# Spare identity products in TensorE's waits around the transpositions of a two-layer graph network

## The diff under test

The helper `spare` writes products of the identity with itself into columns 0 to 127 of a PSUM bank that is free at that time. They are put at four places of TensorE's queue: 4 after `project(0)`, 5 after `neighbours(2)`, 2 between the transpositions of units 0 and 1, and 10 ahead of those of unit 2. Three waits are added, for the identity, for VectorE's having read bank `P_y[0]` (`y_ready`), and for ScalarE's having read the bank that `P_conv2[0]` shares with the turned residual (`x1T_ready`). No other engine's queue is changed.

```diff
+            def spare(free, n):
+
+                for _ in range(n):
+                    pe.matmul(free[:, 0:128], ident[:, :], ident[:, :], start=True, stop=True)
+
...
             neighbours(0)
             project(0)
+            pe.wait_ge(ident_ready, 1)
+            spare(P_z[3], 4)
             neighbours(1)
             degrees(*graphs(2)[0])
             degrees(*graphs(2)[1])
             project(1)
             neighbours(2)
+            pe.wait_ge(y_ready, 1)
+            spare(P_y[0], 5)
             residual(0)
             project(2)
             hidden_state(0)
+            spare(P_y[0], 2)
             hidden_state(1)
             conv1(0)
             messages(0)
...
             conv2_parts(0, 0, 6)
             features(0)
             conv2_parts(0, 6, 8)
+            pe.wait_ge(x1T_ready, 1)
+            spare(P_conv2[0], 10)
             hidden_state(2)
             conv2_parts(0, 9, 11)
             distances(0)
```

## What the kernel has to compute

```python
def reference(x, adj, ...):
    h = relu(layernorm(x))                       # x: 32 graphs x 256 nodes x 128
    x = x + L0(h, adj, W, a)                     # graph attention: softmax over neighbours, elu
    h = relu(layernorm(x))
    x = x + L1(h, adj, ...)
    return x

def L1(x, mask, ...):
    xc = transpose(x, (0, 2, 1))
    h = relu(bn(conv1d(xc, conv1_w)))            # one tap
    h = bn(conv1d(h, conv2_w, pad 8))            # 17 taps
    x_conv = transpose(relu(h + xc))
    s = x @ w_se.T + b_se
    A = exp(-squared_distances(s)) * mask
    x_nmp = A @ relu(x @ w_msg.T + b_msg)
    r, z, n = gates(concat(x_conv, x_nmp) @ w_ih.T + b_ih, x @ w_hh.T + b_hh)   # a GRU cell
    return (1 - z) * n + z * x
```

## Baseline

| what | value |
|---|---|
| time, median of 3 runs | 93.0 us (92.92 to 93.42) |
| span of the profiled execution | 90.8 us on the slowest core (core 3), 87.4 to 90.8 us over the cores |
| busy on core 3 | PE 64.5 us, DVE 58.8, ACT 41.5, POOL 39.5 |
| chain that ended last | PE 41%, DVE 18%, issue 15%, DMA 11% |
| mean granted TensorE clock | 0.958 on core 3, 0.858 (core 6) to 0.958 over the cores |

### One profiled run, no edit

One profiled execution on the slowest core, in us unless ns is written; L12 is line 12 of the kernel. 1 busy time (PEld: TensorE's weight loads), 2 busy tenths in 40 slices (PEclk: granted clock), 3 DMA queues, 4 the chain that ended last, 5 costly groups with the idle time before them and its releaser, 6 DMA issues.

```text
span 90.8 us, 1601 instructions; the slowest of 8 cores (87.4 to 90.8 us)
## 1 busy us (share of the span) xinstructions
PE 64.5 (71%) x374; PEld 59.0 (65%) x374; DVE 58.8 (65%) x176; ACT 41.5 (46%) x98; POOL 39.5 (44%) x76
## 2 busy tenths in 40 slices
PE   0012487297819679999079999549999999999800
PEld 0010475297619569989078999548989999989600
DVE  2320791789997997589915628994778682463760
ACT  0006121677488573972425807563747402083430
POOL 5139177188969940669900553970310000013000
PEclk9999999999999999999955599999999999999998
DMA  0959999510000000000000000000000000300003
GB/s 7 152 72 163 309 274 339 212 71 0 0 4 0 0 0 7 4 0 0 0 0 0 0 0 0 7 0 0 0 0 0 7 0 0 110 6 0 4 4 116
DMA packets 2601, 4.24 MB, mean 47 GB/s; under 512 B 288, under 2 KB 1568, under 8 KB 2592
## 3 DMA queue, kind: packets, MB, share of 16 engines
q1 hardware_dynamic: 2592, 4.14, 16.7%
HBM read 3.62 MB, written 0.52 MB: 46 GB/s over the span
## 4 chain that ended last, share of the span: by engine, by line
PE 41%; DVE 18%; issue 15%; DMA 11%; SPq 5%; ACT 4%; DVEq 1%; POOL 1%; ACTq 0%; POOLq 0%
DMA adjT_sb<-adjT 11%; PE bank L539 6%; PE bank L664 6%; PE bank L541 6%; PE bank L540 6%; PE bank L666 5%; PE bank L665 5%; DVE n L1069 5%; PE bank L584 3%; DVE affL L1198 2%; PE bank L685 2%; DVE y L1125 2%; SPq L342 1%; DVE feat L1183 1%; ACT h0H L814 1%
## 5 line engine op out<-in xcount | busy, mean ns | idle before, releaser
L664 PE MATMUL bank<-diffH,w2H 128*128 128x256 f32 x34 | 10.6, 313 | 0.0
L665 PE MATMUL bank<-diffL,w2H 128*128 128x256 f32 x34 | 10.3, 303 | 0.0
L666 PE MATMUL bank<-diffH,w2L 128*128 128x256 f32 x34 | 10.3, 302 | 0.0
L489 POOL TENSOR_TENSOR x<-hT,zT 128x512 f32<-128x512 f32 x2 | 2.6, 1300 | 15.1 <-ACT zT L796 15.1
L463 POOL TENSOR_TENSOR w2L<-w_raw,w2H 128x512 fp32r<-128x512 f32 (+1 forms) x6 | 7.7, 1313 | 0.0
L1069 DVE TENSOR_SCALAR n<-x,mv,rstd 128x128 f32<-128x128 f32 x8 | 7.4, 972 | 0.5 <-POOL rstd L404 0.4
L664 PEld LDWEIGHTS bank<-diffH,w2H 128*128 128x128 f32 x34 | 7.3, 214 | 0.0
L665 PEld LDWEIGHTS bank<-diffL,w2H 128*128 128x128 f32 x34 | 7.3, 213 | 0.0
L666 PEld LDWEIGHTS bank<-diffH,w2L 128*128 128x128 f32 x34 | 7.1, 210 | 0.0
L483 POOL TENSOR_TENSOR aff<-aff,adjT_sb 128x512 f32<-128x512 f32 x2 | 2.6, 1286 | 9.7 <-ACT aff L913 9.7
L404 POOL TENSOR_TENSOR rstd<-var,minus_half 128x2 f32<-128x2 f32 (+1 forms) x6 | 4.9, 823 | 2.8 <-DVE var L1063 2.0
(11 more groups left out here) (165 smaller groups left out, 237.8 us busy)
## 6 DMA issues: line engine op xcount, KB each, us to landing
adjT_sb<-adjT SPq DMA_DIRECT2D x4, 256.0 KB, 8.6
w_raw<-conv SPq DMA_DIRECT2D x1, 576.0 KB, 10.8
w_raw<-conv SPq DMA_DIRECT2D x1, 512.0 KB, 10.2
out<-c SPq DMA_DIRECT2D x4, 128.0 KB, 1.8
ih_raw<-ih SPq DMA_DIRECT2D x1, 384.0 KB, 10.6
x_sb<-x SPq DMA_DIRECT2D x2, 128.0 KB, 2.8
x_sb<-x SPq DMA_DIRECT2D x1, 256.0 KB, 7.6
hh_raw<-hh SPq DMA_DIRECT2D x1, 192.0 KB, 9.6
```

Of the source, the lines that this page charges most:

```text
L664: pe.matmul(result, w2H[:, k, :], mH[:, :, window], start=first, stop=False)
L665: pe.matmul(result, w2H[:, k, :], mL[:, :, window], start=False, stop=False)
L666: end = pe.matmul(result, w2L[:, k, :], mH[:, :, window], start=False, stop=last)
```

## Expected

It took the kernel to be bound in turn by VectorE's normalisation and by TensorE, which then works without a break. From 93.0 us it took 2.0 us (clock kept up) and 0.4 us (earlier products): 90.6 us, range 88.6 to 93.2 us.

## Timing with the edit

New time over old: 0.974, so faster.

| what | before | after |
|---|---|---|
| time, median of 4 runs | 92.96 us (92.73 to 93.42) | 90.38 us (90.06 to 91.59) |
| ratio | | 0.974, 95% interval 0.9691 to 0.9789 |
| span of the profiled execution, slowest core | 90.8 us (core 3) | 88.8 us (core 0) |
| spans over the cores | 87.4 to 90.8 us | 85.4 to 88.8 us |
| mean granted TensorE clock over the cores | 0.858 to 0.958 | 0.941 to 0.980 |

A forecast was written before the change was run, and what follows sets the result against it.

The forecast's parts named there:

- the two terms of the forecast: 2.0 us kept from holding the clock up in the last wait, and 0.4 us from the earlier spare products.
- The change adds work only to waits: Spare products go where TensorE waits 1.93, 2.38 and 2.83 us, so they were to add work only there.
- 3.2 us saved at pair 1's messages, 2.0 us kept: Behind the last wait, 6.4 us of work takes 3.2 us if the clock stays up; 2.0 us kept after losses.
- The discount for TensorE's next wait: Some of the 3.2 us is lost where TensorE next waits for VectorE's features; part of the cut to 2.0 us.
- Cores that still see a fall: Some of the 3.2 us is lost in cores whose clock still falls; part of the cut to 2.0 us.
- 0.4 us from the earlier groups: Earlier spare products may raise the clock before the first convolutions, where TensorE mostly waits for others: 0.4 us more.
- A slower kernel: The whole kernel slower by over 0.5%, given a chance of 0.12.

## Review

### Why the prediction was right, and where its terms were off

It forecast 90.6 us from 93.0 us, a gain of 2.4 us; measured were 90.38 us from 92.96 us, a gain of 2.6 us (ratio 0.974, 0.9691 to 0.9789). That the two lie so close is partly luck. In a second comparison the same kernel took 91.53 us (89.75 to 92.61) against 92.61 us, a gain of 1.1 us, and the two terms of the forecast were each off, as said below.

**The main cause.** Before the change TensorE waited 2.3 to 3.0 us for VectorE's normalisation of pair 1's input, and on all eight cores its granted clock fell to 0.50 in that wait or within 1.6 us after it. The work behind the wait then ran at that clock, on the path. With the ten spare products in the wait no core lost the clock there, and the stretch from the transpositions of pair 1's input to those of its residual shrank from 32.6 to 30.3 us in the mean. Over nine profiles of seven kernels the 38 cores on which the clock was not low in this stretch took 30.1 or 30.2 us, the other 34 took 31.4 to 33.1 us. With this group alone no core lost the clock in the wait, and the kernel took 92.04 us against 92.56 us in one comparison and 91.07 us against 92.61 us in another (ratio 0.9824, 0.9691 to 0.9958). With the other three groups alone all eight lost it, the stretch took 32.6 us as before, and the kernel took 0.9964 of the time before (0.993 to 0.9998). How the gain in time divides between the groups is less sure than the cause: the ten products alone gave 0.5 and 1.5 us, the whole change 2.6 and 1.1 us. In the traces only granted levels of 1.00 and 0.50 were seen, with convolution passes at 0.12 and 0.21 us. Work that nobody reads was enough to keep the higher one: in the six profiles with ten or more spare products in the last wait none of 48 cores lost it there.

**The change adds work only to waits: right.** The author's estimate was 0.43 us for a spare product at the low clock, two instructions of near 0.21 us each, and half of it, 0.22 us, at the full clock, thus 2.2 us for ten, with 0.7 of the 2.83 us left idle. In the trace five took 2.14 us early in the kernel (25.40 us on core 0), and the ten took 2.23 us and left 0.75 us on the cores that arrived early. On four of eight cores nothing was left, because TensorE reached the wait later, but even there the transpositions followed the normalisation by the same 0.25 us as before. That this hangs on the size is shown by 20 products instead of ten: the transpositions came 2.0 us late on the slowest core, and the whole gain was gone (ratio 1.0016, 0.9965 to 1.0066).

**3.2 us saved at pair 1's messages, 2.0 us kept: both sizes were off.** From the slowest core before (core 3) to the slowest after (core 0) the way from the transpositions to VectorE's read of the messages went from 8.27 to 5.47 us, 2.8 us less. The 3.2 us are half of the 6.4 us from 46.0 to 52.4 us, in which the granted clock was 0.50 before, and no run shows them: the same work took 3.6 us at 1.00, because a pass of the convolution went from 0.21 to 0.12 us and four transpositions behind a wait from 1.09 to 0.63 us. The 0.44 us of four transpositions late in the kernel is only their piece of the chain of waits; in the timeline the same four take 0.60 us. All 2.8 us were kept: the stretch to the residual went from 32.9 to 30.1 us. The discount for TensorE's next wait, for VectorE's features, was wrong for such a core. That wait stood there before with 1.26 us and after with 1.29 us; it moved with the rest. Core 4 was low from 44.3 to 58.0 us before, twice as long as core 3, and had no wait there at all; it gained no more than 2.8 us. The mean gain over the cores is 2.3 us, because cores 0, 1 and 7 were still at the full clock for 1.4 to 1.5 us from the start of the transpositions on and had lost only 1.5 to 2.0 us.

**Cores that still see a fall: right in kind, at another place.** No core fell in or just behind the filled wait, which is where the prediction looked, but core 6 fell at 57.8 us, after 1.3 and 1.0 us of idle time in two later waits, and needed 31.5 us where the others needed 30.1 or 30.2. With the last group alone six of eight cores did so in one profile and three of eight in another. This loss of 1.3 to 3.0 us on a core is the new weak point, and probably most of the spread between executions of one kernel. With 5 and 3 spare products in these two waits as well, no core of eight fell, and the kernel took 89.74 us (88.78 to 94.71), against 91.53 us (89.75 to 92.61) of the change as it stands beside it. One such profile could be chance, so that these fills help is not shown.

**0.4 us from the earlier groups: near 0.3 us when measured alone, and not where the slowest core gained.** They do raise the clock sooner (on core 0 four instructions of `project` took 0.61 us at 28.68 us, against 1.06 us at 28.30 us on core 3 before), but between the transpositions of the first two units TensorE then waits 2.25 us, of which nothing is filled any more, against 0.98 us on the slowest core before. The clock fell at 34.0 us and came back at 40.9 us. The stretch from the first transpositions to those of pair 1's input was 18.9 us in the mean before and after. In a second profile of the same kernel six cores needed only 18.0 or 18.1 us, four of them with no fall there at all. In the four profiles of kernels with the earlier groups 11 of 32 cores took 18.0 or 18.1 us there; in the four without them and with at most ten spare products none of 32 did, and the shortest took 18.3 us. So the groups can save up to 1.0 us on a core, but on 21 of the 32 they saved less or nothing. Alone, the groups gave 0.3 us (ratio 0.9964).

**A slower kernel**, which had a chance of 0.12, did not come. One way to it was a faster TensorE that meets a longer wait before the last transpositions, loses the clock there anyway, and runs the ten products at the low clock; at 0.43 us each they would end 1.5 us behind the 2.83 us wait, which less the 0.4 us of the earlier groups is 94.1 us, an estimate. TensorE reached that wait at the full clock and on half of the cores too late to idle in it. A longer wait with a fall behind it did come, but between the transpositions of the first two units, where it left the stretch at the 18.9 us of before.

### What to carry to other kernels

A wait of TensorE in or behind which the clock falls costs more than its length: here the work behind the 2.83 us wait took 6.39 us, and 3.60 us where the clock was kept. Price the work behind a wait at both paces (0.21 and 0.12 us for a pass of the convolution), and where that work is on the path, fill the wait with products into a free bank. Size the fill to end just before the awaited data at the full clock, since four products in place of ten left two of eight cores to fall and twenty cost all that the clock gave. Then look on every core, not only on the slowest, for the next wait in which the clock falls, and expect it to differ between executions.

### What the runs showed of the hardware

- How much idle time a core survives is not one number. With 2.3 to 3.0 us idle in the last wait all 16 cores of two profiles lost the clock (before, and the earlier groups alone); with 1.3 to 2.1 us two of eight did; with 0 to 0.75 us none of 48. But idle times of 1.3 and 1.0 us with work between them cost 12 of 40 cores the clock. These are the five profiles that fill the last wait with ten products or more and leave the later waits open. One of the other 28 cores, core 5 of the change in its first profile, had a single wait of 2.54 us there and kept the clock.
- The fall need not come inside the idle time. Before the change core 5 fell inside it, at 43.9 us, 1.0 us before its transpositions at 44.9 us; but core 1 fell at 47.0 us, 1.5 us after it had resumed work at 45.5 us.
- How long the clock stays low says little of the cost: before the change it was low for 3.4 us (core 7) to 13.7 us (core 4), and these cores needed 31.6 and 32.9 us for the same stretch, core 3 with 6.8 us low also 32.9 us.
- The record of the clock did not show the pace ahead of its first event. On core 3, in the profile before the change, this event is the fall at 45.6 us, and the record shows 1.00 from 33 to 38 us, while passes of 256 columns followed each other at 0.21 us (35.31 and 35.52 us), which is the pace seen at 0.50. There the durations decide.
